# A mixture-of-experts block on one core: routing steps woven between the long steps of other token groups

## The chip, the cores and the metric

The kernel runs on 1 core of one Trainium2 chip. The metric is device microseconds of one execution, median of several runs. Engines are named as in the profile: PE (matrix multiply) with its weight load PEld, DVE (vector), ACT (scalar), POOL (GpSimd), SP (the queue that starts most transfers).

## The reference

2048 tokens of 256 values (8 batches of 256). First a cross-attention in which each token takes the best two of its allowed sets, then a mixture of 8 experts (hidden width 1024) of which each token takes two. Cut to what matters:

```python
x = x + tanh(g_xattn) * xattn(layernorm(x), ctx, ...)     # top 2 of 64 sets, softmax of the two
h = layernorm(x)
logits = h @ gate_w + gate_b                               # 8 experts
val, idx = top_k(logits, 2)
comb = softmax(val) on one_hot(idx) * alpha
for e in range(8):
    out += (gelu(h @ fc1_w[e] + fc1_b[e]) @ fc2_w[e] + fc2_b[e]) * comb[:, e]
x = x + tanh(g_ffn) * out
```

## The kernel before, in words

The tokens are 16 tiles of 128 in 4 groups g of 4 tiles (`NG`, `GT`). A first stage (attention and routing) goes over the groups; a second runs the experts over 39 tiles of up to 128 gathered tokens. Between the two stands a sort by expert:

- `add_attention(g)` (L940, DVE) adds the attention to the token rows (`x1_ready`, one count a pair of tiles) and then makes `ugate`, the sums for the gate and the row mean (`ugate_ready`). `squares(g)` (L709, ACT) makes the sums of squares, writing its unneeded squares into `xn`; `variance2(g)` (DVE) and `rsqrt(g)` (POOL, a power) make the scale `rs16`; `shift(g)` (DVE) the shift; `normalise(g)` (L721, ACT) writes the normalised rows `xn` and their f16 high part; `row_low(g)` (L974, DVE, 128x1024) the f16 low part. `keep_rows(g)` (L384, SP) then stores the rows in memory (`xrows`).
- `route(g)` (L979, DVE) makes the logits, their top two, the marks `picks`, running counts `earlier` (4 dependent adds, one a tile) and the weights `comb`; each step waits for the one before it on a semaphore. `ranks(g)` (PE) turns counts into ranks within an expert, in bank 7. `slots(g)` (L1027, DVE) turns ranks into a column and a row number, `place_f`.
- `rank_rows(g)` (L1044, DVE, 128x1024) and `column_rows(g)` (L1293 on POOL for g = 0 to 2, eight instructions `at_col` of 128x128; L1053 on DVE for g = 3) make one-hot rows `at_rank` and `at_col`. `token_table(g)` (L529, PE, 8 matmuls) multiplies them; the sum over the 4 groups in bank 1 is the table of which token sits where. `at_rank` and `at_col` are one buffer each for g = 0 to 2, so group g waits for `tokens_ps` of group g - 1; group 3 uses the space of `xn`.
- `table_units()` (L1063, DVE) sorts the experts by their counts (7 dependent steps), `first_tiles()` (L1093) makes the column numbers of the first four tiles.
- ACT copies the table (`tokens_at`, L796), PE multiplies it with the columns (L548), DVE casts the result to row numbers (`fetch_at`, L1105). POOL then gathers rows by `xrows` (L1318) once all stores have landed, SP transposes them by DMA (L401), and PE begins the experts (L575, L593). DVE goes on with the tables of all tiles (`table_tiles`, L1110 on) beside this.

All engines run in order; the order of the groups is written out by hand (DVE from L1194 to L1228, PE from L542, ACT from L775, POOL from L1305, SP from L388). On DVE it is, from L1194:

```python
shift(0); route(0); pick_sets(3); slots(0); rank_rows(0); row_low(0)
variance2(1); weigh_sets(3); add_attention(2)
shift(1); route(1); variance2(2); slots(1); rank_rows(1); row_low(1)
add_attention(3); shift(2); route(2); variance2(3); slots(2); rank_rows(2); row_low(2)
shift(3); route(3); row_low(3); slots(3); rank_rows(3); column_rows(3)
table_units(); first_tiles(); first_fetch()
```

`pick_sets(3)` and `weigh_sets(3)` are the top-two step of the attention for group 3. On PE, `for g in 1..3: ranks(g); token_table(g - 1)`, then `token_table(3)`.

Of the kernel before, what the change touches and what calls it, by code (L numbers as in the profile page):

```python
# [5 lines left out]
ALU = mybir.AluOpType  # L6
# [7 lines left out]
P = 128  # L14
# [19 lines left out]
def flamingo_block(nc, x, ctx_sets, token_sets, g_xattn, g_ffn, desc, w_q, b_q, gate_w, gate_b,  # L34
# [36 lines left out]
    with ExitStack() as stack:  # L71
# [106 lines left out]
        at_rank = [sb("at_rank", [P, GT * 2, P], F16)] * (NG - 1) + [last_rows[:, 0, :, :]]  # L178
        at_col = [sb("at_col", [P, GT * 2, P], F16)] * (NG - 1) + [last_rows[:, 1, :, :]]
# [171 lines left out]
        def _(sp):  # L351
# [53 lines left out]
        def _(pe):  # L405
# [269 lines left out]
        def _(act):  # L675
# [33 lines left out]
            def squares(g):  # L709

                if g >= 2:
                    act.wait_ge(row_ready, g - 1)
                act.wait_ge(ugate_ready, g + 1)
                for t in range(GT):
                    n = g * GT + t
                    if t % 2 == 0:
                        act.wait_ge(x1_ready, 2 * g + t // 2 + 1)
                    act.activation(xn[:, g % 2, t, :], xs[:, n, :], ACT.Square, bias=ugate[:, g, t, E:G1],  # L718
                                   accum_out=sq_sum[:, n:n + 1]).then_inc(sq_ready, 1)

            def normalise(g):  # L721
                act.wait_ge(shift_ready, g + 1)
                act.wait_ge(sq_ready, (g + 1) * GT)
                for t in range(GT):
# [52 lines left out]
            route_exp(0)  # L777
            normalise(0)
            keep_gate(3)
            set_exp(3)  # L780
# [19 lines left out]
            weights_hi(0, unit_regions(0))  # L800
# [38 lines left out]
        def _(v):  # L839
# [74 lines left out]
            def pick_sets(g):  # L914
                v.wait_ge(pair_used, 2 * g + 2)
                v.wait_ge(rs1_ready, g + 1)
                for t in range(GT):
# [3 lines left out]
                    op.then_inc(scores_read if t == GT - 1 else vec_step, 1)  # L921
                v.wait_ge(vec_step, done.up(GT - 1))
# [3 lines left out]
                v.wait_ge(vec_step, done.up(GT))  # L926
# [3 lines left out]
                for t in range(GT):  # L930
                    v.match_replace(rep[:, spot[t], :], two8[:, t, :], masked[:, t, :], CHOSEN).then_inc(vec_step, 1)
                done.up(GT)
# [7 lines left out]
            def add_attention(g):  # L940
# [7 lines left out]
                v.wait_ge(vec_step, done.up())  # L948
                for j in range(2):
                    v.wait_ge(attn_ps, 2 * g + j + 1)  # L950
                    for t in range(2):
# [5 lines left out]
                v.tensor_tensor(ugate[:, g, :, :], gates[:, :, 0:G1], scale_a[:, g, :].unsqueeze(2).to_broadcast([P, GT, G1]),  # L957
                                ALU.mult).then_inc(gate_read, 1)
                v.wait_ge(gate_read, g + 1)
                v.wait_ge(xgate_ready, g + 1)  # L960
                v.tensor_tensor(ugate[:, g, :, :], ugate[:, g, :, :], xgate[:, g, :, :], ALU.add).then_inc(ugate_ready, 1)  # L961
# [12 lines left out]
            def row_low(g):  # L974
                v.wait_ge(hi_ready, g + 1)
                v.tensor_tensor(rows[:, g, :, P:2 * P].bitcast(F16), xn[:, g % 2, :, :], rows[:, g, :, 0:P].bitcast(F16),
                                ALU.subtract).then_inc(row_ready, 1)

            def route(g):  # L979
# [5 lines left out]
                v.wait_ge(vec_step, done.up())  # L985
# [4 lines left out]
                v.wait_ge(vec_step, done.up())  # L990
                for t in range(GT):
                    v.max(gtop[:, t, :], logit[:, t, :]).then_inc(vec_step, 1)
                v.wait_ge(vec_step, done.up(GT))
                v.tensor_scalar(gneg[:, :], gtop[:, :, 0], -1.0, None, ALU.mult).then_inc(gneg_ready, 1)
                v.tensor_copy(gtwo[:, :, 0:2], gtop[:, :, 0:2]).then_inc(vec_step, 1)
                v.wait_ge(vec_step, done.up())
                for t in range(GT):
                    v.match_replace(gmark[:, t, :], gtwo[:, t, :], logit[:, t, :], CHOSEN).then_inc(vec_step, 1)
                v.wait_ge(vec_step, done.up(GT))
                v.tensor_single_scalar(picks[:, r, :], gmark[:, :, :], CHOSEN, op=ALU.is_equal).then_inc(vec_step, 1)  # L1000
                v.wait_ge(vec_step, done.up())

                def add_picks(t):
                    n = g * GT + t
                    v.tensor_tensor(earlier[:, n + 1, :], earlier[:, n, :], picks[:, n, :], ALU.add).then_inc(  # L1005
                        picks_ready if t == GT - 1 else vec_step, 1)

                add_picks(0)
                v.wait_ge(gexp_ready, g + 1)
                v.tensor_tensor(comb[:, :, :], picks[:, r, :], gexp[:, :, :], ALU.mult).then_inc(vec_step, 1)  # L1010
                v.wait_ge(vec_step, done.up(2))
                add_picks(1)
                v.tensor_reduce(gden[:, :], comb[:, :, :], AX.X, ALU.add).then_inc(vec_step, 1)
                v.wait_ge(vec_step, done.up(2))
                add_picks(2)
                v.reciprocal(gden[:, :], gden[:, :]).then_inc(vec_step, 1)
                v.wait_ge(vec_step, done.up(2))
                add_picks(3)
                v.tensor_tensor(comb[:, :, :], comb[:, :, :], gden[:, :].unsqueeze(2).to_broadcast([P, GT, E]),
                                ALU.mult).then_inc(vec_step, 1)  # L1020
                v.wait_ge(vec_step, done.up())
                v.wait_ge(picks_ready, g + 1)
                v.tensor_tensor(rows[:, g, :, W_COMB:ROW].bitcast(F32), comb[:, :, :],
                                alpha_bc[:, :].unsqueeze(1).to_broadcast([P, GT, E]), ALU.mult).then_inc(vec_step, 1)
                v.wait_ge(vec_step, done.up())

            def slots(g):  # L1027
                v.wait_ge(rank_ps, g + 1)
                v.tensor_tensor(pick_slots[:, :, :], picks[:, g * GT:(g + 1) * GT, :],
                                bank[7][:, 0:GT * E].rearrange("p (t e) -> p t e", t=GT), ALU.mult).then_inc(rank_read, 1)  # L1030
# [4 lines left out]
                v.wait_ge(vec_step, done.up(GT))  # L1035
                v.tensor_copy(slot_i[:, :].rearrange("p (t k) -> p t k", k=2), slot_f[:, :, 0:2]).then_inc(vec_step, 1)
                v.wait_ge(vec_step, done.up())
                v.tensor_single_scalar(place_i[:, 0, :], slot_i[:, :], 7, op=ALU.logical_shift_right).then_inc(vec_step, 1)
                v.tensor_single_scalar(place_i[:, 1, :], slot_i[:, :], P - 1, op=ALU.bitwise_and).then_inc(vec_step, 1)
                v.wait_ge(vec_step, done.up(2))  # L1040
                v.tensor_copy(place_f[:, g, :, :], place_i[:, :, :]).then_inc(slots_ready, 1)  # L1041
                v.wait_ge(slots_ready, g + 1)

            def rank_rows(g):  # L1044
                if 1 <= g < NG - 1:
                    v.wait_ge(tokens_ps, g)
                if g == NG - 1:
                    v.wait_ge(row_ready, g)
                v.tensor_tensor(at_rank[g][:, :, :], iota[:, :].unsqueeze(1).to_broadcast([P, GT * 2, P]),
                                place_f[:, g, 1, :].unsqueeze(2).to_broadcast([P, GT * 2, P]),  # L1050
                                ALU.is_equal).then_inc(at_rank_ready, 1)

            def column_rows(g):  # L1053
                for j in range(GT * 2):
                    n = g * GT + j // 2
                    op = v.tensor_scalar(at_col[g][:, j, :], iota[:, :], place_f[:, g, 0, j:j + 1], token[:, n:n + 1],
                                         ALU.is_equal, ALU.mult)
                op.then_inc(last_col_ready, 1)
# [4 lines left out]
            def table_units():  # L1063
                v.tensor_tensor(cnt[:, :], bank[7][:, GT * E:(GT + 1) * E], region[:, :], ALU.subtract).then_inc(vec_step, 1)
                v.wait_ge(vec_step, done.up())
                v.scalar_tensor_tensor(out=key[:, :], in0=cnt[:, :], scalar=float(E), in1=rev_e[:, :],
                                       op0=ALU.mult, op1=ALU.add).then_inc(vec_step, 1)
                v.tensor_scalar(cnt_i[:, :], cnt[:, :], float(P - 1), None, ALU.add).then_inc(vec_step, 1)
                v.wait_ge(vec_step, done.up(2))
                v.tensor_tensor(ahead, by_expert(key[:, :]), key[:, :].unsqueeze(2).to_broadcast([P, E, E]),  # L1070
                                ALU.is_gt).then_inc(vec_step, 1)
                v.tensor_single_scalar(tl_i[:, :], cnt_i[:, :], 7, op=ALU.logical_shift_right).then_inc(vec_step, 1)
                v.wait_ge(vec_step, done.up(2))
                v.tensor_reduce(place[:, :], ahead, AX.X, ALU.add).then_inc(vec_step, 1)
                v.tensor_copy(tl[:, :], tl_i[:, :]).then_inc(vec_step, 1)
                v.wait_ge(vec_step, done.up(2))
                v.tensor_tensor(at_place, by_expert(place[:, :]), iota64[:, 0:E].unsqueeze(2).to_broadcast([P, E, E]),
                                ALU.is_equal).then_inc(vec_step, 1)
                v.tensor_tensor(ahead_tl, ahead, by_expert(tl[:, :]), ALU.mult).then_inc(vec_step, 1)
                v.tensor_scalar(place_less[:, :], place[:, :], -1.0, None, ALU.add).then_inc(vec_step, 1)  # L1080
# [287 lines left out]
```

## Time and profile before

| | us |
|---|---|
| median of 3 runs (332.71 to 334.68) | 334.28 |
| the profiled execution | 334.29 |
| its span, first to last instruction | 332.2 |
| fetch_at (L1105) starts | 92.30 |
| first expert matmul (L575) starts | 100.09 |

The span is 2.1 us shorter than the execution that it comes from. Times in rows are us from the start of the span.

### The profile page before, as it was taken

How to read it: one execution, taken by the hardware profiler on the slowest of the kernel's cores; microseconds unless marked ns; L12 is line 12 of the kernel's file. 1: busy time of each engine (PE TensorE's matmuls, PEld its weight loads, DVE VectorE, ACT ScalarE, POOL GpSimd, SP SyncE). 2: the span in 40 equal slices, each digit the busy share in tenths (PEclk: the TensorE clock that was granted, in tenths of full speed). 3: DMA queues.
4: the chain of work that ended last, by engine and by line, in shares of the span. 5: the costliest groups of instructions: out<-in, count | busy, mean ns of one | idle time of the engine just before them, and what ended most of it. 6: DMA issues, size and time to landing. Idle time of an engine off the chain costs nothing. (4 is left out here: it accounts for less than half of the span.)

```text
span 332.2 us, 9315 instructions
## 1 busy us (share of the span) xinstructions
PE 266.4 (80%) x3110; PEld 247.9 (75%) x3110; DVE 208.7 (63%) x647; ACT 170.4 (51%) x478; POOL 161.3 (49%) x126
## 2 busy tenths in 40 slices
PE   2999961512208999999999999999999999989930
PEld 2998851411108899999999999989999999989920
DVE  5885779788987896567656765666564444443400
ACT  2042582565064767656765667566644444444410
POOL 5110205788261375564556454746564646462430
PEclk9995555555556999999999999999999999999975
DMA  6999999631123044535442544274444445445211
GB/s 182 360 373 380 374 377 372 227 129 65 65 48 83 19 68 78 92 63 76 83 82 51 88 75 82 52 82 82 73 76 82 71 79 70 77 61 71 31 19 15
DMA packets 47694, 40.16 MB, mean 121 GB/s; under 512 B 24113, under 2 KB 44354, under 8 KB 47650
## 3 DMA queue, kind: packets, MB, share of 16 engines
q1 hardware_dynamic: 39520, 28.85, 29.1%
q0 software_dynamic: 7488, 10.39, 20.7%
q8 instruction: 28, 0.46, 0.6%
q10 hardware_dynamic: 642, 0.33, 0.4%
q14 instruction: 16, 0.13, 0.1%
HBM read 25.07 MB, written 9.37 MB: 104 GB/s over the span
## 5 line engine op out<-in xcount | busy, mean ns | idle before, releaser
L575 PE MATMUL bank<-xTp,wreg 128*128 128x128 f16 x1872 | 155.3, 221 | 9.6 <-DMA xTp<-xs 8.0
L593 PE MATMUL bank<-wreg,rows 128*128 x936 | 150.7, 273 | 0.8 <-DVE rows L1248 0.8
L575 PEld LDWEIGHTS bank<-xTp,wreg 128*128 x1872 | 131.0, 99 | 18.6 <-DMA xTp<-xs 8.4
L813 ACT ACTIVATE rows<-bank,maskbias 128x128 f32<-128x128 f32 x312 | 89.1, 371 | 86.9 <-PE bank L575 43.6
L1326 POOL DMA_INDIRECT out_dram<-xn,add_at x39 | 76.0, 1949 | 85.0 <-ACT xn L823 53.3
L593 PEld LDWEIGHTS bank<-wreg,rows 128*128 128x128 f16 x936 | 80.6, 98 | 5.6 <-DVE rows L1248 1.3
L1246 DVE TENSOR_SCALAR rows<-rows 128x512 f16<-128x512 f32 x78 | 33.4, 428 | 64.1 <-ACT rows L813 64.1
L1318 POOL DMA_INDIRECT xs<-xrows,fetch_at x39 | 48.3, 1238 | 29.1 <-issue 11.3
L1248 DVE SCALAR_TENSOR_TENSOR rows<-rows 128x512 f16<-128x512 f32 x78 | 54.1, 693 | 2.7
L1173 DVE SCALAR_TENSOR_TENSOR wreg<-wreg (+1 forms) x16 | 36.7, 2293 | 11.4 <-ACT wreg L748 9.5
L748 ACT ACTIVATE wreg<-wreg (+1 forms) x16 | 30.7, 1921 | 5.6 <-DVE wreg L1173 3.6
L1291 POOL TENSOR_TENSOR rs<-ve,neg_half 128x4 f32<-128x4 f32 x8 | 8.3, 1033 | 45.2 <-DVE ve L851 24.9
L1299 POOL TENSOR_SCALAR at_col<-iota,place_f,token 128x128 f16<-128x128 f32 x24 | 24.0, 1011 | 1.8 <-DVE place_f L1041 1.8
L823 ACT ACTIVATE xn<-bank,maskbias 128x256 f32<-128x256 f32 x39 | 19.4, 499 | 3.3 <-PE bank L593 3.3
L427 PE MATMUL bank<-rhs_c,xTp 128*128 128x73 f32 x64 | 13.5, 396 | 0.0
L687 ACT ACTIVATE xTp<-bank 128x512 f32<-128x512 f32 x8 | 4.8, 597 | 16.4 <-PE bank L413 16.4
L427 PEld LDWEIGHTS bank<-rhs_c,xTp 128*128 128x128 f32 x64 | 13.0, 309 | 0.1
L413 PE MATMUL bank<-ident,xs 128*128 128x128 f32 x32 | 7.6, 415 | 5.9 <-DMA xs<-in_x_dram 5.9
L471 PE MATMUL bank<-picks,before 128*128 128x32 f32 x8 | 2.5, 405 | 11.4 <-DVE earlier L1005 11.4
L1237 DVE COPY maskbias<-b1T 128x8 f32 x39 | 6.9, 176 | 7.1 <-issue 5.5
L447 PEld LDWEIGHTS bank<-ctxgw,wT 64*128 64x128 f32 x32 | 8.1, 325 | 4.0 <-ACT wT L707 3.6
L718 ACT ACTIVATE xn<-xs,ugate 128x256 f32<-128x256 f32 x16 | 7.9, 497 | 6.1 <-DVE ugate L961 6.1
(195 smaller groups left out, 213.0 us busy)
## 6 DMA issues: line engine op xcount, KB each, us to landing
wreg<-in_L_ffn_fc_w_dram SPq DMA_DIRECT2D x16, 1024.0 KB, 12.7
xrows<-rows SPq DMA_DIRECT2D x4, 528.0 KB, 3.0
xs<-in_x_dram SPq DMA_DIRECT2D x4, 512.0 KB, 8.5
out_dram<-xs SPq DMA_DIRECT2D x4, 512.0 KB, 8.5
xs<-xrows,fetch_at POOLq DMA_INDIRECT x39, 3.3
xTp<-xs SPq DMA_TRANSPOSE x39, 2.7
out_dram<-xn,add_at POOLq DMA_INDIRECT x39, 4.3
ctx_sb<-in_ctx_dram SPq DMA_DIRECT2D x1, 512.0 KB, 8.6
```

The costliest lines, as they stand in the source:

```text
L427: mm = pe.matmul(bank[2 + g % 2][:, q * NR:(q + 1) * NR], xTp[:, j, t, k, :], rhs_c[:, k, :], start=(k == 0), stop=(k == KC - 1))
L575: mm = pe.matmul(put, w, xT[:, i % NX, x_part, k, :], start=(k == 0 and n == 0), stop=(k == KC - 1 and n == 2))
L593: mm = pe.matmul(yb, h, w, start=False, stop=(c == FC - 1 and n == 2))
L748: act.activation(whalf[:, bass.ds(at[1], 1), 0:UNIT].rearrange("p a n -> p (a n)"), wreg[:, bass.ds(at[0], 1), :].rearrange("p a n -> p (a ...
L813: op = act.activation(h32[i % 2][:, f * P:(f + 1) * P], bank[2 * (i % 2) + half][:, c * P:(c + 1) * P], ACT.Gelu, bias=b1cur[:, i % NX, f: ...
L823: act.activation(y_sb[:, i % 2, :], bank[ypos[i % 2]][:, 0:D], ACT.Copy, scale=wcur[:, i % NX:i % NX + 1]).then_inc(y_ready, 1)
L1173: v.scalar_tensor_tensor(out=whalf[:, bass.ds(at[1], 1), UNIT:2 * UNIT].rearrange("p a n -> p (a n)"), in0=wreg[:, bass.ds(at[0], 1), :].r ...
L1246: v.tensor_scalar(hhi[i % 2][:, c], h32[i % 2][:, c], H_SCALE, None, ALU.mult).then_inc(hi_done, 1)
L1248: v.scalar_tensor_tensor(out=hlo[i % 2][:, c], in0=h32[i % 2][:, c], scalar=H_SCALE, in1=hhi[i % 2][:, c], op0=ALU.mult, op1=ALU.subtract) ...
L1299: op = pool.tensor_scalar(at_col[g][:, j, :], iota[:, :], place_f[:, g, 0, j:j + 1], token[:, n:n + 1], ALU.is_equal, ALU.mult)
L1318: pool.indirect_dma_start(out=xg[:, i % NXG, :], out_offset=None, in_=xrows[:, :], in_offset=bass.IndirectOffsetOnAxis(ap=fetch_at[:, i:i ...
L1326: pool.indirect_dma_start(out=out[:, :], out_offset=bass.IndirectOffsetOnAxis(ap=add_at[:, i:i + 1], axis=0), in_=y_sb[:, i % 2, :], in_of ...
```

## The change

The steps of `route` and `slots` are the same instructions, but a function `beside(k)` is called after each step and may issue other work there. `rank_rows` and `row_low` are cut into four pieces of 128x256 (one a tile); `column_rows` takes a range. `slots` takes over the weights `comb` from `route`, as a second chain. Two one-hot buffers per group are laid in unused weight space and new tiles, so the waits on `tokens_ps` are gone. `table_units` is cut into 7 steps; six of them are issued inside and just ahead of `slots(3)`. In `add_attention`, `ugate` is made ahead of the second pair of rows. `squares(2)` and `squares(3)` write to PSUM, and the wait on `row_ready` moves to `normalise`. On SP, each `keep_x1(g + 2)` stands one place earlier; on ACT, `set_exp(3)` stands ahead of `normalise(0)`; the first value load of a weight region stands ahead of `weights_hi`.

```diff
+        spare = whalf[:, NU, :].rearrange("p (a j q) -> p a j q", a=4, j=GT * 2)
+        at_rank = [spare[:, g, :, :] for g in range(NG - 1)] + [last_rows[:, 0, :, :]]
+        at_col = [spare[:, 3, :, :]] + [sb(f"at_col{g}", [P, GT * 2, P], F16) for g in (1, 2)] + [last_rows[:, 1, :, :]]
...
             keep_x1(1)
+            keep_x1(2)
             keep_rows(0)
-            keep_x1(2)
+            keep_x1(3)
             keep_rows(1)
-            keep_x1(3)
...
-            for g in range(1, NG):
-                ranks(g)
-                token_table(g - 1)
-            token_table(NG - 1)
+            ranks(1)
+            ranks(2)
+            token_table(0)
+            ranks(3)
+            token_table(1)
+            token_table(2)
+            token_table(3)
...
+            def rank_rows(g, q):
+                if g == NG - 1:
+                    v.wait_ge(row_ready, g)
+                op = v.tensor_tensor(at_rank[g][:, 2 * q:2 * q + 2, :], iota[:, :].unsqueeze(1).to_broadcast([P, 2, P]),
+                                     place_f[:, g, 1, 2 * q:2 * q + 2].unsqueeze(2).to_broadcast([P, 2, P]), ALU.is_equal)
+                if q == GT - 1:
+                    op.then_inc(at_rank_ready, 1)
...
+            def route(g, beside):
...
-                v.wait_ge(vec_step, done.up())
+                at = done.up()
+                beside(1)
+                v.wait_ge(vec_step, at)
...
+            def slots(g, beside):
+                picked = picks[:, g * GT:(g + 1) * GT, :]
                 v.wait_ge(gexp_ready, g + 1)
+                v.wait_ge(picks_ready, g + 1)
+                v.tensor_tensor(comb[:, :, :], picked, gexp[:, :, :], ALU.mult).then_inc(vec_step, 1)
+                weight_at = done.up()
+                beside(0)
+                v.wait_ge(rank_ps, g + 1)
+                v.tensor_tensor(pick_slots[:, :, :], picked, bank[7][:, 0:GT * E].rearrange("p (t e) -> p t e", t=GT),
+                                ALU.mult).then_inc(rank_read, 1)
+                v.wait_ge(vec_step, weight_at)
...
+            def last_sets(k):
+                if k == 2:
+                    pick_scores(3, range(0, 2))
+                if k == 3:
+                    pick_scores(3, range(2, 4))
+                if k == 4:
+                    sets_at[0] = pick_top(3)
...
+            def rows_before(g):
+                def step(k):
+                    if k < GT:
+                        rank_rows(g - 1, k)
+                    elif k < 2 * GT:
+                        row_low(g - 1, k - GT)
+                return step
...
             shift(0)
+            route(0, last_sets)
+            add_attention(2)
+            slots(0, alone)
             weigh_sets(3)
             shift(1)
+            route(1, rows_before(1))
+            add_attention(3)
             variance2(2)
+            slots(1, alone)
+            shift(2)
+            route(2, rows_before(2))
...
             variance2(3)
+            slots(2, alone)
             shift(3)
+            route(3, rows_before(3))
+            def order_beside(k):
+                if k >= 1:
+                    v.wait_ge(vec_step, order_at[0])
+                    order_at[0] = table_units(k)
+            v.wait_ge(rank_ps, NG)
+            order_at[0] = table_units(0)
+            slots(3, order_beside)
+            for t in range(GT):
+                row_low(3, t)
+            rank_rows(3, 0)
+            v.wait_ge(vec_step, order_at[0])
+            order_at[0] = table_units(6)
+            rank_rows(3, 1)
+            rank_rows(3, 2)
+            rank_rows(3, 3)
...
+            column_rows(3, 0)
+            column_rows(3, 1)
+            column_rows(3, 2)
+            first_tiles(lambda: column_rows(3, 3))
...
+            column_rows(0, range(0, 6))
             rsqrt(2, ve2, rs16, ve2_ready, rs16_ready)
+            column_rows(0, range(6, 8))
+            column_rows(1, range(0, 3))
             rsqrt(3, ve2, rs16, ve2_ready, rs16_ready)
+            column_rows(1, range(3, 8))
+            column_rows(2, range(0, 8))
```

## Rows read from the trace of the kernel before

**Rows 1.** Windows: us, then PE, PEld, DVE, ACT, POOL busy, clock, DMA share, GB/s.

```profile
92.50:100.00 7.50, 0.00 (x0) 0.00 (x0) 6.52 (x17) 5.04 (x4) 5.70 (x4) 0.50 0.23 54
...
120.00:320.00 200.00, 196.45 (x2612) 183.51 (x2609) 114.35 (x226) 113.89 (x334) 109.61 (x71) 1.00 0.45 72
```

**Rows 2.** Timeline, all engines, 85 to 101 us: start, us, engine, line, names, count [idle before].

```profile
86.66 2.13 DVE L1056 TENSOR_SCALAR xn<-iota,place_f,token 128x128 f16<-128x128 f32 x8
88.71 0.16 DVE L1064 TENSOR_TENSOR cnt<-bank,region 128x8 f32<-128x8 f32 x1
...
88.85 1.03 PE L538 MATMUL bank<-xn 128*128 128x128 f16 x8 [2.81 <-DVE xn L1056]
...
89.92 0.28 ACT L796 ACTIVATE tokens_at<-bank 128x128 f16<-128x128 f32 x1 [6.97 <-PE bank L538]
...
92.30 0.16 DVE L1105 CAST fetch_at<-bank 128x4 uint32<-128x4 f32 x1 [0.35 <-PE bank L548]
...
93.39 1.51 POOL L1318 DMA_INDIRECT xs<-xrows,fetch_at  x1 [8.45 <-DVE fetch_at L1105]
...
100.09 5.28 PE L575 MATMUL bank<-xTp,wreg 128*128 128x128 f16 x48 [7.83 <-DMA xTp<-xs]
```

**Rows 3.** Waits of DVE, 41.1 to 92.5 us: total, times, longest.

```profile
DVE comb L1010 <- ACT gexp L734: 3.4, 3, 1.9
```

**Rows 4.** Timeline, DVE, 74.8 to 77.8 us: end of slots(2), rank_rows(2), row_low(2).

```profile
74.83 0.17 DVE L1036 CAST slot_i<-slot_f 128x8 int32<-128x8 f32 x1
75.03 0.17 DVE L1038 TENSOR_SCALAR place_i<-slot_i 128x8 int32<-128x8 int32 x1
75.11 0.17 DVE L1039 TENSOR_SCALAR place_i<-slot_i 128x8 int32<-128x8 int32 x1
...
75.52 1.22 DVE L1049 TENSOR_TENSOR at_rank<-iota,place_f 128x1024 f16<-128x1024 f32 x1
...
76.66 1.22 DVE L976 TENSOR_TENSOR rows<-xn,rows 128x1024 f16<-128x1024 f32 x1
```

**Rows 5.** Groups of DVE instructions, 41 to 100 us: busy, mean ns, idle before.

```profile
L937 DVE SCALAR_TENSOR_TENSOR pick_buf<-pick_buf 128x256 f32<-128x256 f32 x1 | 0.4, 417 | 0.0
```

**Rows 6.** Timeline, DVE: pick_sets(3); first steps of route(1 to 3); row_low(1); slots(3).

```profile
47.08 0.86 DVE L919 SCALAR_TENSOR_TENSOR pick_buf<-bank,rs,maskbias 128x64 f32<-128x64 f32 x4
...
56.20 0.19 DVE L983 TENSOR_TENSOR logit<-ugate,rs 128x32 f32<-128x32 f32 x1
...
64.83 1.22 DVE L976 TENSOR_TENSOR rows<-xn,rows 128x1024 f16<-128x1024 f32 x1
...
69.10 0.37 DVE L983 TENSOR_TENSOR logit<-ugate,rs 128x32 f32<-128x32 f32 x1
...
77.87 0.28 DVE L983 TENSOR_TENSOR logit<-ugate,rs 128x32 f32<-128x32 f32 x1
...
84.20 0.18 DVE L1029 TENSOR_TENSOR pick_slots<-picks,bank 128x32 f32<-128x32 f32 x1
```

**Rows 7.** Timeline, POOL's one-hot columns and one power; DVE's row_low(3) among them.

```profile
54.69 6.26 POOL L1299 TENSOR_SCALAR at_col<-iota,place_f,token 128x128 f16<-128x128 f32 x8
...
63.76 2.88 POOL L1299 TENSOR_SCALAR at_col<-iota,place_f,token 128x128 f16<-128x128 f32 x1 [0.89 <-DVE place_f L1041]
...
73.66 1.04 POOL L1291 TENSOR_TENSOR rs<-ve,neg_half 128x4 f32<-128x4 f32 x1 [1.48 <-DVE ve L966]
...
82.33 2.61 POOL L1299 TENSOR_SCALAR at_col<-iota,place_f,token 128x128 f16<-128x128 f32 x2
...
83.06 1.23 DVE L976 TENSOR_TENSOR rows<-xn,rows 128x1024 f16<-128x1024 f32 x1 [1.02 <-ACT rows L729]
```

**Rows 8.** Timeline, PE: first and last part of ranks(3).

```profile
81.58 0.60 PE L469 MATMUL bank<-earlier,ones 128*128 128x8 f32 x2 [6.57 <-DVE earlier L1005]
...
82.46 0.61 PE L473 MATMUL bank<-earlier,ones 128*128 128x32 f32 x2
```

**Rows 9.** DMA issues: count, KB each, median us to landing.

```profile
xrows<-rows SPq DMA_DIRECT2D x4, 528.0 KB, 3.0
```

More of the change, by code:

```diff
@@ L717, in squares @@
                         act.wait_ge(x1_ready, 2 * g + t // 2 + 1)
-                    act.activation(xn[:, g % 2, t, :], xs[:, n, :], ACT.Square, bias=ugate[:, g, t, E:G1],
+                    put = xn[:, g, t, :] if g < 2 else bank[t // 2 * 2][:, t % 2 * D:(t % 2 + 1) * D]
+                    act.activation(put, xs[:, n, :], ACT.Square, bias=ugate[:, g, t, E:G1],
                                    accum_out=sq_sum[:, n:n + 1]).then_inc(sq_ready, 1)
@@ L723, in normalise @@
                 act.wait_ge(sq_ready, (g + 1) * GT)
+                if g >= 2:
+                    act.wait_ge(row_ready, g - 1)
                 for t in range(GT):
@@ L777, in _ @@
             route_exp(0)
+            set_exp(3)
             normalise(0)
             keep_gate(3)
-            set_exp(3)
             act.wait_ge(b2_in, 16 * 2)
@@ L799, in _ @@
                 act.wait_ge(w_in[u], 16)
-            weights_hi(0, unit_regions(0))
+            first = unit_regions(0)
+            weights_hi(0, first)
             at = unit_regions(1)
@@ L912, in _, with pick_scores @@
             norm1(1)
-            def pick_sets(g):
+            def pick_scores(g, tiles):
                 v.wait_ge(pair_used, 2 * g + 2)
                 v.wait_ge(rs1_ready, g + 1)
-                for t in range(GT):
+                for t in tiles:
                     n = g * GT + t
@@ L956, in add_attention @@
                     op.then_inc(x1_ready, 1)
[L957 to L961, printed above, removed]
+                    if j == 0:
+                        v.wait_ge(gate_read, g + 1)
+                        v.wait_ge(xgate_ready, g + 1)
+                        v.tensor_tensor(ugate[:, g, :, :], ugate[:, g, :, :], xgate[:, g, :, :], ALU.add).then_inc(ugate_ready, 1)
             def variance2(g):
@@ L972, in shift, with row_low, column_rows @@
                 v.tensor_tensor(shift2[:, r], ugate[:, g, :, E], rs16[:, r], ALU.mult).then_inc(shift_ready, 1)
-            def row_low(g):
+            def row_low(g, t):
                 v.wait_ge(hi_ready, g + 1)
-                v.tensor_tensor(rows[:, g, :, P:2 * P].bitcast(F16), xn[:, g % 2, :, :], rows[:, g, :, 0:P].bitcast(F16),
-                                ALU.subtract).then_inc(row_ready, 1)
-            def route(g):
+                op = v.tensor_tensor(rows[:, g, t, P:2 * P].bitcast(F16), xn[:, g % 2, t, :],
+                                     rows[:, g, t, 0:P].bitcast(F16), ALU.subtract)
+                if t == GT - 1:
+                    op.then_inc(row_ready, 1)
+            def rank_rows(g, q):
[5 more added lines that the diff above has]
+                    op.then_inc(at_rank_ready, 1)
+            def column_rows(g, q):
+                for j in range(2 * q, 2 * q + 2):
+                    op = v.tensor_scalar(at_col[g][:, j, :], iota[:, :], place_f[:, g, 0, j:j + 1],
+                                         token[:, g * GT + q:g * GT + q + 1], ALU.is_equal, ALU.mult)
+                if q == GT - 1:
+                    op.then_inc(last_col_ready, 1)
+            def route(g, beside):
                 r = slice(g * GT, (g + 1) * GT)
@@ L1041, in slots @@
+                done.up()
+                beside(4)
+                v.wait_ge(vec_step, slot_at)
                 v.tensor_copy(place_f[:, g, :, :], place_i[:, :, :]).then_inc(slots_ready, 1)
+                v.wait_ge(vec_step, done.n)
+                beside(5)
                 v.wait_ge(slots_ready, g + 1)
[L1044 to L1058, printed above, removed]
             def by_expert(row):
                 return row.unsqueeze(1).to_broadcast([P, E, E])
[L1063 to L1080, printed above, removed]
-                v.wait_ge(vec_step, done.up(3))
-                v.tensor_tensor(at_place, at_place, by_expert(two_e[:, :]), ALU.mult).then_inc(vec_step, 1)
-                v.tensor_reduce(first_tile[:, :], ahead_tl, AX.X, ALU.add).then_inc(vec_step, 1)
-                v.tensor_tensor(follows, by_expert(place[:, :]), place_less[:, :].unsqueeze(2).to_broadcast([P, E, E]),
-                                ALU.is_equal).then_inc(vec_step, 1)
-                v.wait_ge(vec_step, done.up(3))
@@ L1193, in _, with alone @@
             v.wait_ge(vec_step, done.up())
-            shift(0)
-            route(0)
-            pick_sets(3)
-            slots(0)
-            rank_rows(0)
-            row_low(0)
-            variance2(1)
+            def last_sets(k):
+                if k == 2:
+                    pick_scores(3, range(0, 2))
+                if k == 3:
+                    pick_scores(3, range(2, 4))
+                if k == 4:
+                    sets_at[0] = pick_top(3)
+                if k == 5:
+                    v.wait_ge(vec_step, sets_at[0])
+                    sets_at[0] = pick_two()
+                if k == 6:
+                    v.wait_ge(vec_step, sets_at[0])
+                    pick_marks(range(0, 2))
+                if k == 7:
+                    pick_marks(range(2, 4))
+                if k == 8:
+                    variance2(1)
+            def rows_before(g):
[5 more added lines that the diff above has]
+                return step
+            def alone(k):
+                return
+            sets_at = [0]
+            shift(0)
+            route(0, last_sets)
+            add_attention(2)
+            slots(0, alone)
             weigh_sets(3)
-            add_attention(2)
             shift(1)
-            route(1)
+            route(1, rows_before(1))
+            add_attention(3)
             variance2(2)
-            slots(1)
-            rank_rows(1)
-            row_low(1)
+            slots(1, alone)
+            shift(2)
+            route(2, rows_before(2))
             v.wait_ge(b2_hi, 1)
@@ L1212, in _ @@
                                    op0=ALU.mult, op1=ALU.subtract).then_inc(b2_ready, 1)
-            add_attention(3)
-            shift(2)
-            route(2)
             variance2(3)
-            slots(2)
-            rank_rows(2)
-            row_low(2)
+            slots(2, alone)
             shift(3)
-            route(3)
-            row_low(3)
-            slots(3)
-            rank_rows(3)
-            column_rows(3)
-            table_units()
-            first_tiles()
+            route(3, rows_before(3))
[3 more added lines that the diff above has]
+                    order_at[0] = table_units(k)
+            order_at = [0]
+            v.wait_ge(rank_ps, NG)
+            order_at[0] = table_units(0)
+            slots(3, order_beside)
+            for t in range(GT):
+                row_low(3, t)
[5 more added lines that the diff above has]
+            rank_rows(3, 3)
+            v.wait_ge(vec_step, order_at[0])
+            column_rows(3, 0)
+            column_rows(3, 1)
+            column_rows(3, 2)
+            first_tiles(lambda: column_rows(3, 3))
             first_fetch()
```

149 lines of the change are left out of this document (96 added, 53 removed).

## The prediction

> **What bounds the kernel now.** I read the page first: PE is the busiest engine, but its digits are low between 42 and 100 us. The windows then part the run in two [rows 1]. From 120 to 320 us PE is busy 196.45 of 200 us: the experts are bound by PE, and the change touches nothing in them. From 92.5 to 100 us PE does nothing. So only the time at which the experts can start is at stake, and it should carry over to the end one to one.
>
> The timeline shows what that start hangs on [rows 2]: DVE's last one-hot columns (from 86.66) end at 88.79; PE's last part of the token table runs 88.85 to 89.88, ACT's copy 89.92 to 90.20; fetch_at starts at 92.30, POOL's gather at 93.39, the first expert matmul at 100.09. From the copy to fetch_at only one small matmul is needed, some 0.4 us; the other 1.7 us are DVE's order chain, which starts at 88.71 [rows 2], after the columns, and gives PE the column numbers. Before that DVE is the long stream: it handles the four groups in one row. Its waits on others are few; the largest is 3.4 us in three, for ACT's exponentials [rows 3]. Much of the rest is latency: a step that needs the one before starts 0.20 us after it (74.83 to 75.03), one that doesn't 0.08 (75.03 to 75.11) [rows 4]. So some 0.12 us of each dependent step is free to be filled, and long operations overlap by 0.08 too: 75.52 to 76.66 is 1.14 for an operation of 1.22 [rows 4].
>
> **A piece.** rank_rows and row_low are two calls of 1.22 us a group, four pieces each after the change. The nearest row is an operation of 128x256, 0.417 us [rows 5]; with the next one starting 0.08 before its end a piece costs 0.34, four cost 1.36 instead of 1.14. Bounds: 0.29 (a quarter of 1.14, no fixed part) and 0.46 (nothing overlaps, 0.04 of wait). I take 0.34.
>
> The Trainium skill ("VectorE: DVE Perf Modes", The DRAIN you can't avoid) says that the next operation waits for the pipe to empty and that a semaphore behind each operation costs nothing extra; by that, nothing would be gained by filling. It is the first rival's rule; the 0.08 beside the 0.20 of rows 4 speak against it here.
>
> **Group 0, up to route(1), 56.20 before [rows 6].** rank_rows(0) and row_low(0), 2 x 1.14 = 2.28, move behind this point, into route(1). pick_sets(3) ran alone from 47.08 [rows 6] for 2.6 us, to slots(0); now its 18 instructions lie in the gaps of route(0) and in the wait for the exponentials, of which the longest, 1.9 us, was here [rows 3]. I count the whole 2.6 as hidden. slots as two chains side by side fills five steps of 0.12: 0.6. Together 5.5: route(1) starts at 50.7. The moved set_exp(3) puts normalise(0) on ACT some 1 us later; row_low(0) needs it only halfway into route(1), which covers that. If the cover failed, 1 us.
>
> **Groups 1 and 2.** New route with 8 pieces: 8 x 0.34 = 2.7, plus its own steps at issue distance, which I count as 2.0 (8 match instructions and 4 maxima near 1.0, the last two adds dependent at 0.2 each, seven steps near 0.1): 4.7. POOL's at_col run at the same time, and DVE's small steps show it: the first step of route takes 0.19 where no at_col of POOL delays it and 0.28 or 0.37 where one does [rows 6]. I add 0.7 a route: 5.4. slots is 1.55 with shift. Group 1 was 56.20 to 66.05 (end of row_low(1)) = 9.85 [rows 6], now 5.4 + 1.55 = 6.95, since add_attention(3) stands between and covers ranks(1): 2.9 less. Group 2 was 69.10 [rows 6] to 77.88, the end of row_low(2) [rows 4], = 8.8, now 5.4 + 1.55 + 0.9 of wait for ranks(2), which nothing covers: 7.85, so 0.9 less. route(3): 77.87 [rows 6] - 5.5 - 2.9 - 0.9 = 68.6.
>
> **Group 3 to fetch_at.** route(3) ends at 68.6 + 5.4 = 74.0. Before, row_low(3) stood in front of slots(3) and ran while PE made the ranks, 81.58 to 83.07 [rows 8]; now DVE waits the whole 1.5 for them: 75.5. That is a new wait, and everything left on DVE is behind it. slots(3) with 12 order instructions in its gaps: 31 issues at 0.1, 3.1: 78.6. row_low(3) and rank_rows(3): 2 x 1.36, and the last order step 0.14: 81.5. The columns of group 3 take 2.05 (86.66 to 88.71 [rows 2]), the six small operations of first_tiles 0.6: 84.2. The columns' numbers are then ready ahead of the table, so fetch_at follows the last at_col by table 1.09, copy 0.32 and 0.4: 86.0.
>
> POOL has its own sum to the same point. A column instruction costs 0.78 undisturbed (6.26 for 8 [rows 7]). One that met rank_rows and row_low took 2.88, that is 2.1 more, and it came free only as both had ended [rows 7]. Eight pieces block 2.7 of a route at least; where they follow one another without a gap POOL gets nothing in between, so I take 3.0, with 3.3 as the upper value. Start: slots(0) ends 0.5 before route(1) (weigh_sets lies between), 50.2, plus 0.89 of reaction [rows 7]: 51.1. Six columns 4.7 + 3.0, power 1.04 [rows 7]: 59.8. DVE needs that for shift(2) at 50.7 + 6.95 + 2.45 for add_attention(3) = 60.1, so it fits by 0.3. Five columns 3.9 + 3.0 + 1.04: 67.8, needed at 68.5. Thirteen columns 10.1 + 3.0 + 2.4 beside row_low(3) and rank_rows(3): 83.3. token_table(2) then 1.04, token_table(3) 1.04, then 0.7: 86.1. The two sums end together. For collisions between DVE's last columns and POOL's I add 0.4: fetch_at at 86.5, 5.8 earlier than 92.30.
>
> **What costs nothing.** Rows in memory: the last store starts at the end of row_low(3), about 80, and lands 3.0 later [rows 9], 83; the gather is due at 86.5 + 1.1. SP's earlier keep_x1 lie between stores that have time. squares to PSUM, the earlier ugate and the freed buffers act on ACT, PE and POOL ahead of their due times as laid out above; bounds 0 and 1 us either way. weights_hi starts 0.7 after the copy instead of at 92.24, ahead of DVE's use. From fetch_at on everything shifts.
>
> **Sum.** 334.29 (the profiled execution, span 332.2 and 2.1 around it; the median is 334.28) - 5.8 = **328.5 us**. By itself this case lies between 326.0 (both contention terms halved) and 331.0 (pieces at 0.40, POOL stalls 3.3, no fill in group 0's last step).
>
> **Rivals.**
> - *Nothing collides*: without the 0.7 a route and with POOL in time DVE alone decides; 3 x 0.7 and the 0.4 come back: 326.0. For it: many at_col ran at 0.78 beside DVE's small steps [rows 7]. Against: 0.28 and 0.37 [rows 6].
> - *Latency isn't hidden*: 32 pieces at 0.46 are 14.7 against 8 x 1.14 = 9.1; the 5.6 lost eat the gain: 334.1. Against it: 0.08 between independent steps [rows 4].
> - *POOL is shut out for whole routes* of 5.4, 2.4 more each: 7.2 later on POOL, whose powers then hold shift(2) and shift(3): 335.7. For it: 2.88 [rows 7]. Against: maxima and match steps leave gaps of 0.3 and 0.6 between pieces.
> - *DVE's pieces wait for POOL* (the slower side): if each of the 32 pieces finds a column instruction in flight and waits on average half of its 0.78, that is 12.5 us: 328.5 + 12.5 = 341. From 0.18 a piece the gain is gone, from 0.29 it is over 1% slower. Against: row_low(3) began at 83.06 among running columns and took 1.23, its undisturbed 1.22, while two columns took 2.61 instead of 1.56: POOL waited, not DVE [rows 7]. The Trainium skill ("SBUF — State Buffer", Who interferes with whom) says of an operation with two SBUF inputs and a GpSimd one that the first to issue holds the shared port for its whole length and the other blocks fully; by that this rival would be the likely case, and rows 7 show only one side of it.
> - *The start comes earlier but the experts don't follow* (rows land late, or the weights): half the gain, 331.4.
>
> **Chances.** The forecast 0.60, nothing collides 0.14, latency 0.09, POOL shut out 0.08, the start not followed 0.04, pieces wait 0.05. About 1% (3.3 us) is what a measurement of this kernel can tell; faster needs under 330.9. The forecast's own upper end touches that (0.01 of it above): faster 0.59 + 0.14 = 0.73; same 0.01 + 0.09 + 0.08 + 0.04 = 0.22; slower 0.05. The range of 8 in 10 reaches from 325.0 (rival one and 1 us for the edits priced at nothing) to 334.0; it leaves out the shut-out POOL, the waiting pieces and about half of the latency case, 0.17.
>
> **What would show it.** In the profile after: fetch_at near 86.5 and the first L575 matmul near 94.3; between matmul start and end no change. Pieces of 128x256 near 0.42, starts 0.43 apart within route; routes of 5.4; a wait of DVE for ranks of about 1.5 ahead of slots(3) and 0.9 in slots(2); at_col with mean near 1.2 on POOL, ending with DVE's last columns. Pieces of over 0.6, or a DVE that waits for rs, would show the rivals. The forecast is wrong if route(1) starts after 53, or if fetch_at comes early and the first matmul doesn't.

## The result, and the profile after

The changed kernel takes 323.13 us (median of 10 runs) against 333.14 us (10 runs) of the kernel before: a ratio of 0.9686, 95% interval 0.9643 to 0.9728. The ratio is taken from the fast runs alone, as some executions fall into a slower state, and so differs a little from the quotient of the two medians. The forecast was 328.5 with a range from 325.0: the sign was right, the gain was 10 us and not 5.8, and the time lies below the range. The profiled execution took 322.94 us, its span 321.1.

The timeline of the kernel after, from the end of DVE's part to the first matmuls of both expert layers (columns as in [rows 2]):

```profile
76.33 1.62 DVE L1015 TENSOR_SCALAR xn<-iota,place_f,token 128x128 f16<-128x128 f32 x6
...
78.39 0.58 DVE L1015 TENSOR_SCALAR xn<-iota,place_f,token 128x128 f16<-128x128 f32 x2
...
80.10 0.28 ACT L805 ACTIVATE tokens_at<-bank 128x128 f16<-128x128 f32 x1 [10.15 <-PE bank L540]
...
80.66 0.16 DVE L1168 CAST fetch_at<-bank 128x4 uint32<-128x4 f32 x1 [1.69 <-PE bank L553]
...
87.63 5.18 PE L580 MATMUL bank<-xTp,wreg 128*128 128x128 f16 x48 [7.01 <-DMA xTp<-xs]
...
96.05 0.50 PE L598 MATMUL bank<-wreg,rows 128*128 x3 [0.91 <-DVE rows L1354]
```

fetch_at starts at 80.66 instead of 92.30 [rows 2], 11.6 earlier. From it to the end of the span it is 240.4 us, and was 239.9 (332.2 - 92.30): the gain is carried over but for 0.5. The first matmul comes 6.97 behind fetch_at instead of 7.79, and this part is not kept: the first matmul of the second layer stands 15.39 behind fetch_at, and stood 15.34 behind it before (107.64), since its operands come from DVE's stream. So fetch_at is the point to read, not the first matmul.

DVE alone: the first steps and pieces of route(1) and two rows of its end, the first steps of route(2) and route(3), and the wait for ranks(3):

```profile
48.35 0.18 DVE L1026 TENSOR_TENSOR logit<-ugate,rs 128x32 f32<-128x32 f32 x1
48.46 0.51 DVE L1008 TENSOR_TENSOR wreg<-iota,place_f 128x256 f16<-128x256 f32 x1
48.89 0.18 DVE L1033 TENSOR_TENSOR logit<-logit,gb_bc 128x32 f32<-128x32 f32 x1
48.99 0.41 DVE L1008 TENSOR_TENSOR wreg<-iota,place_f 128x256 f16<-128x256 f32 x1
49.33 0.36 DVE L1039 MAX8 gtop<-logit 128x8 f32<-128x8 f32 x4
...
52.33 0.41 DVE L999 TENSOR_TENSOR rows<-xn,rows 128x256 f16<-128x256 f32 x1
52.67 0.35 DVE L1059 TENSOR_TENSOR earlier<-earlier,picks 128x8 f32<-128x8 f32 x2
...
56.87 0.19 DVE L1026 TENSOR_TENSOR logit<-ugate,rs 128x32 f32<-128x32 f32 x1
...
64.27 0.26 DVE L1026 TENSOR_TENSOR logit<-ugate,rs 128x32 f32<-128x32 f32 x1
...
70.49 0.17 DVE L1118 TENSOR_TENSOR cnt<-bank,region 128x8 f32<-128x8 f32 x1 [1.58 <-PE bank L475]
```

A step and a piece (128x256, a quarter of rank_rows or row_low) alternate with no gap: a piece of 0.41 starts 0.10 behind a step and the next step 0.34 behind the piece. route(1) lasts from 48.35 to 53.02, 4.67 us; the three woven routes take 4.67, 4.59 and 4.63. POOL beside them, one-hot columns and powers:

```profile
47.95 6.35 POOL L1403 TENSOR_SCALAR wreg<-iota,place_f,token 128x128 f16<-128x128 f32 x6 [3.21 <-DVE place_f L1107]
55.44 1.04 POOL L1397 TENSOR_TENSOR rs<-ve,neg_half 128x4 f32<-128x4 f32 x1 [1.14 <-DVE ve L989]
56.48 1.86 POOL L1403 TENSOR_SCALAR wreg<-iota,place_f,token 128x128 f16<-128x128 f32 x2
58.32 3.65 POOL L1403 TENSOR_SCALAR at_col<-iota,place_f,token 128x128 f16<-128x128 f32 x3
62.19 1.04 POOL L1397 TENSOR_TENSOR rs<-ve,neg_half 128x4 f32<-128x4 f32 x1 [0.22 <-DVE ve L989]
63.23 12.58 POOL L1403 TENSOR_SCALAR at_col<-iota,place_f,token 128x128 f16<-128x128 f32 x13
```

Six, two, three and thirteen columns make 24 in 24.4 us, 1.02 each; in the kernel before the 24 took 24.0, so the weave itself cost POOL little. The last ends at 75.81, DVE's last columns at 78.97: POOL is not the bound, and it is POOL that waits for DVE ahead of the powers for groups 2 and 3 (1.14 and 0.22). The waits of DVE from route(0) to fetch_at (total, times, longest):

```profile
DVE fetch_at L1168 <- PE bank L553: 1.7, 1, 1.7
DVE cnt L1118 <- PE bank L475: 1.6, 1, 1.6
DVE den L967 <- PE bank L449: 0.4, 1, 0.4
DVE pick_slots L1074 <- PE bank L475: 0.4, 1, 0.4
```

The 3.4 us for ACT's exponentials [rows 3] are gone; new are the 1.6 for ranks(3) ahead of slots(3).

**Two parts of the 11.6.** The first step of route(0) after, and then before, there with the first running count (`earlier`) of each of the four routes:

```profile
39.46 0.19 DVE L1026 TENSOR_TENSOR logit<-ugate,rs 128x32 f32<-128x32 f32 x1
```

```profile
41.64 0.19 DVE L983 TENSOR_TENSOR logit<-ugate,rs 128x32 f32<-128x32 f32 x1
...
43.67 0.17 DVE L1005 TENSOR_TENSOR earlier<-earlier,picks 128x8 f32<-128x8 f32 x1
...
58.68 0.37 DVE L1005 TENSOR_TENSOR earlier<-earlier,picks 128x8 f32<-128x8 f32 x1
...
71.50 0.17 DVE L1005 TENSOR_TENSOR earlier<-earlier,picks 128x8 f32<-128x8 f32 x1
...
80.09 0.37 DVE L1005 TENSOR_TENSOR earlier<-earlier,picks 128x8 f32<-128x8 f32 x1
```

From the first step of route(0) to fetch_at the stretch is 50.66 before (41.64 to 92.30) and 41.20 after (39.46 to 80.66): 9.46 less. The other 2.2 us lie ahead of route(0), where hardly anything was changed. This stretch is the measure in all that follows. A copy of either kernel repeats it within 0.15 us, while whole times of one kernel spread over several.

### The profile page after: what moved, and what is told of

The parts are those of the page before. It is cut to its first block, busy times and chain, and to the rows that moved or that the text cites. A ratio compares the mean times of both kernels' runs of the same rounds, so it can differ in the third digit from the quotient of the medians.

```text
span 321.1 us, 9329 instructions
## 1 busy us (share of the span) xinstructions
PE 264.0 (82%) x3110; PEld 245.8 (77%) x3110; DVE 203.1 (63%) x671; ACT 170.3 (53%) x478; POOL 162.9 (51%) x126
## 2 busy tenths in 40 slices
DMA packets 47695, 40.16 MB, mean 125 GB/s; under 512 B 24113, under 2 KB 44354, under 8 KB 47650
## 4 chain that ended last, share of the span: by engine, by line
DMA 53%; DVE 14%; issue 14%; PE 12%; DVEq 1%; ACT 1%; POOL 0%; POOLq 0%; ACTq 0%
DMA out_dram<-xn,add_at 52%; PE bank L429 4%; PE bank L415 2%; DVE rows L999 2%; PE bank L458 2%; DMA xs<-in_x_dram 2%; PE bank L449 1%; DVE wreg L1008 1%; DVE wreg L1236 1%; DVE xs L978 1%; DVE rows L1354 1%; DVE rows L1352 1%; PE bank L494 1%; DVE xn L1015 1%; ACT wreg L757 1%
## 5 line engine op out<-in xcount | busy, mean ns | idle before, releaser
L1433 POOL DMA_INDIRECT out_dram<-xn,add_at x39 | 78.1, 2004 | 83.3 <-ACT xn L833 56.3
L1425 POOL DMA_INDIRECT xs<-xrows,fetch_at x39 | 47.3, 1212 | 27.5 <-issue 11.3
L1403 POOL TENSOR_SCALAR at_col<-iota,place_f,token 128x128 f16<-128x128 f32 x16 | 16.2, 1027 | 0.0
L429 PE MATMUL bank<-rhs_c,xTp 128*128 128x73 f32 x64 | 13.0, 385 | 0.0
L429 PEld LDWEIGHTS bank<-rhs_c,xTp 128*128 128x128 f32 x64 | 12.3, 296 | 0.1
L415 PE MATMUL bank<-ident,xs 128*128 128x128 f32 x32 | 6.9, 384 | 5.8 <-DMA xs<-in_x_dram 5.8
L592 PE MATMUL bank<-b_split,sel 128*128 128x256 f16 x39 | 10.6, 273 | 0.3 <-DVE wreg L1236 0.3
L415 PEld LDWEIGHTS bank<-ident,xs 128*128 128x128 f32 x32 | 5.9, 209 | 5.9 <-issue 5.8
```

The lines of the kernel that those rows point to most:

```text
L415: mm = pe.transpose(bank[j][:, (t * KC + k) * P:(t * KC + k + 1) * P], xs[:, g * GT + 2 * j + t, k * P:(k + 1) * P], ident[:, :])
L429: mm = pe.matmul(bank[2 + g % 2][:, q * NR:(q + 1) * NR], xTp[:, j, t, k, :], rhs_c[:, k, :], start=(k == 0), stop=(k == KC - 1))
L1425: pool.indirect_dma_start(out=xg[:, i % NXG, :], out_offset=None, in_=xrows[:, :], in_offset=bass.IndirectOffsetOnAxis(ap=fetch_at[:, i:i ...
L1433: pool.indirect_dma_start(out=out[:, :], out_offset=bass.IndirectOffsetOnAxis(ap=add_at[:, i:i + 1], axis=0), in_=y_sb[:, i % 2, :], in_of ...
```

## The experiments

**Both kernels again** (no edit). 

> The changed kernel once more, for a second profile. The stretch from the first step of route(0) to fetch_at was 50.7 us before the change and 41.2 after it; in the same two profiles route(0) began at 41.6 and at 39.5. Theory A (the vector engine's own stream sets the stretch, and the 2.2 us ahead of route(0) are PE's speed in that one execution): the stretch is 41.2 within 0.3 again, the start of route(0) falls anywhere from 39.4 to 41.7. Theory B (the small edits in add_attention make route(0) begin earlier): the start is 39.5 within 0.3 again.

> The kernel before once more, for a second profile. Theory A (PE's speed ahead of 25 us differs between executions of one kernel): the stretch from route(0) to fetch_at is 50.7 within 0.3, route(0) begins anywhere from 39.4 to 41.7. Theory B (the small edits set the start): it begins at 41.6 within 0.3.

The changed kernel's second profile, route(0) and fetch_at:

```profile
41.17 0.19 DVE L1026 TENSOR_TENSOR logit<-ugate,rs 128x32 f32<-128x32 f32 x1
...
82.36 0.16 DVE L1168 CAST fetch_at<-bank 128x4 uint32<-128x4 f32 x1 [1.69 <-PE bank L553]
```

The same two rows of the kernel before:

```profile
41.22 0.19 DVE L983 TENSOR_TENSOR logit<-ugate,rs 128x32 f32<-128x32 f32 x1
...
91.73 0.16 DVE L1105 CAST fetch_at<-bank 128x4 uint32<-128x4 f32 x1 [0.35 <-PE bank L548]
```

The stretch is 41.19 again, and 50.51 (41.22 to 91.73) in the kernel before; but the changed kernel now begins route(0) at 41.17, not 39.46. Theory A holds: the start is not the change's. The run e11 below, the kernel before with an edit that lies behind route(0), began it at 39.27. PE's windows (us, PE busy with its count, granted clock, DMA share, GB/s) show what goes with it, here of the first profile after and then of the run e2 below, whose route(0) begins at 36.34:

```profile
20.00:25.00 5.00, 4.20 (x35) 0.93 1.06 370
25.00:30.00 5.00, 5.00 (x27) 0.50 1.06 375
```

```profile
20.00:25.00 5.00, 4.20 (x37) 1.00 1.07 373
25.00:30.00 5.00, 4.20 (x39) 1.00 1.06 376
30.00:36.00 6.00, 4.64 (x39) 0.94 1.07 378
```

The granted clock falls from full (2.4 GHz) to half (1.2 GHz) in the middle of this stage, in the first profile while PE was busy 14.2 of the 15 us up to 25, and in e2 only after 35. At full clock the 16 matmuls of L429 that follow took 2.01 us (e2, from 25.90), at half 3.69 (the first profile after, from 26.91). Over all thirteen profiles the order is a rough one: the eight in which the clock falls first, between 21 and 24 us, begin route(0) at 40.9 to 41.6, the four in which it falls next, up to 25, at 39.2 to 39.5, and e2 at 36.3; among the first eight a later fall brings no earlier start. The two repeated profiles, which begin alike (41.17 and 41.22), took 324.26 and 333.61 us: 9.35 less for the change alone, in a like pair. Timed in this series the ratio of e1 was 0.9745 (0.9643 to 0.9847), too wide to add anything.

**Rows behind the route** (e2).

```diff
-            route(1, rows_before(1))
+            route(1, alone)
+            for k in range(2 * GT):
+                rows_before(1)(k)
```

and so for groups 2 and 3.

> rank_rows and row_low of the group before run in the same eight pieces, but behind each route instead of between its steps. If steps hide their latency behind pieces (theory A): a route alone takes 2.9 us (its steps 0.12 later each) and eight pieces 2.7, together 0.9 to 1.0 more than the 4.6 of the woven route, three times; the pieces now cover the waits for ranks(2) and ranks(3), 2.0 us, so the stretch from route(0) to fetch_at is 42.1, against 41.2. If nothing was hidden (rival): a route with its pieces takes 4.6 as before and the covered waits make the stretch shorter, 39.2.

Measured: stretch 42.88, with routes alone of 3.49, 3.21 and 3.21 and no wait for ranks(2) or ranks(3) left. Here route(3)'s last steps and what follows, DVE:

```profile
64.88 0.19 DVE L1053 TENSOR_SCALAR picks<-gmark 128x32 f32<-128x32 f32 x1
65.10 1.07 DVE L1059 TENSOR_TENSOR earlier<-earlier,picks 128x8 f32<-128x8 f32 x4
66.09 1.59 DVE L1008 TENSOR_TENSOR wreg<-iota,place_f 128x256 f16<-128x256 f32 x4
67.61 1.51 DVE L999 TENSOR_TENSOR rows<-xn,rows 128x256 f16<-128x256 f32 x4
69.04 0.15 DVE L1118 TENSOR_TENSOR cnt<-bank,region 128x8 f32<-128x8 f32 x1
```

The four dependent adds cost 1.07 in a row, near 0.25 each. Weaving is worth 1.7 us although it uncovers 2.0 us of waits: the latency is hidden. I had the size 0.8 low, since the bare steps took 0.3 to 0.6 more a route than counted. Weaving is in fact worth somewhat more: the clock fell late in this profile, and the part from route(0) to route(1), which the edit does not touch, is 8.38 instead of 8.89, without DVE's wait of 0.4 for PE ahead of `den`. From route(1) to fetch_at it is 34.50 against 32.31, 2.2 more. The whole time, 325.97, has a ratio of 0.9844 (0.9749 to 0.994) to the kernel before.

**The order last** (e3): `slots(3, alone)`, and all seven steps of `table_units` behind `column_rows(3, 3)`.

> The expert order (7 steps) goes back behind the last columns; all else as in the changed kernel. By my forecast, which counted 1.7 us of gain from taking the order off the path at the end, fetch_at comes 1.7 later: stretch 42.9. By the vector engine's sum (theory A): slots(3) loses twelve instructions, 1.4 us, and 0.6 more between the last columns, and the chain adds 1.9 behind them: stretch 41.1, no change within 0.3.

Measured: 40.97, so theory A. The end of DVE's stream:

```profile
78.86 0.15 DVE L1118 TENSOR_TENSOR cnt<-bank,region 128x8 f32<-128x8 f32 x1
...
81.00 0.22 DVE L1146 TENSOR_REDUCE order_f<-ctx_sb 128x8 f32<-128x64 f32 x1
...
81.46 0.27 DVE L1157 TENSOR_SCALAR is_col<-iota_t,col_first,iota_p 128x4 f16<-128x4 f32 x1
...
82.08 0.16 DVE L1168 CAST fetch_at<-bank 128x4 uint32<-128x4 f32 x1 [0.23 <-PE bank L553]
```

At the end the chain runs while PE makes the table and ACT the copy, where DVE otherwise idles (1.69 ahead of fetch_at); ahead of the columns it takes DVE's time instead. Moving it brings nothing to fetch_at. The same part put alone into the kernel before (e11: order beside `slots(3)`, last step ahead of `column_rows(3)`, and `first_tiles` in its new order):

> The kernel before with one part of the change alone: the expert order beside slots(3), and its last step ahead of the last columns. By my forecast's 1.7 us: stretch 49.0. By the vector engine's sum (theory A): the twelve instructions cost 0.8 in slots(3) net of the steps they fill, the chain's 1.9 behind the columns shrinks to 0.2: stretch 49.9 to 50.1, 0.6 to 0.8 less.

Measured: 49.84, 0.8 less than the first profile before and 0.7 less than the second, as theory A had it, not 1.7.

**Few columns** (e4): of POOL's eight columns a group only the last is made, 3 of 24. The other columns are zero, and ACT copies column numbers in place of the token table, so the experts get other rows than the reference's; only the time up to fetch_at is read.

```diff
+                    if j < GT * 2 - 1:
+                        continue
```

> POOL makes only the last one-hot column of each group (3 instructions instead of 24); the other columns are zero, and the token table is replaced by column numbers, so each tile gathers the first 128 tokens: the computation behind the gather is another one. If POOL's columns cost the vector engine 0.7 us a route, as I forecast (rival): routes take 3.9 instead of 4.6 and the stretch is at most 39.1. If POOL yields (theory A): routes stay at 4.5 to 4.6, only a few short steps of 0.25 to 0.27 become 0.17, and the stretch is 40.4 to 41.2.

Measured: 40.44, routes 4.45, 4.44 and 4.55. The 21 columns left out cost DVE 0.76 us over the stretch. Pieces take the same with and without them (groups of DVE, 47 to 81 us, of e4; the kernel after has 418 and 419 ns for these two, over the same window):

```profile
L999 DVE TENSOR_TENSOR rows<-xn,rows 128x256 f16<-128x256 f32 x16 | 6.4, 419 | 0.0
L1008 DVE TENSOR_TENSOR wreg<-iota,place_f 128x256 f16<-128x256 f32 x12 | 5.0, 415 | 0.0
```

**Three more columns** (e8): columns 0 to 2 of group 2 made twice, the extra ones into an unused tile.

> POOL makes three more columns for group 2, into an unused tile. In the profile after its last column ends at 75.8 while the last group's columns end at 79.0. Theory A (POOL has 2.2 us of room): three more at 0.8 to 1.0 take 2.4 to 3.0, fetch_at comes 0.2 to 0.8 later, stretch 41.4 to 42.0, and routes are unchanged at 4.6. If POOL sets the end (rival, my forecast's second sum): 2.4 to 3.0 later, 43.6 to 44.2.

Measured: 41.71; POOL ends at 80.22, counted from route(0) 2.8 later than in the kernel after, and 0.5 of that shows. POOL had room, some 2.3 us.

**Uncut rows** (e7): `rank_rows` and `row_low` of groups 0 to 2 whole, behind the first and the fifth step.

> rank_rows and row_low of groups 0 to 2 run uncut, one operation of 1.14 us behind the first and one behind the fifth step of the next route. If pieces pay by hiding steps (theory A): each route saves 0.44 of cutting and pays six exposed steps of 0.12: 0.3 more a route, 4.9, and the stretch is 42.1. If cutting was only a cost (rival): 4.2 a route, stretch 39.9.

Measured: 42.09, routes 4.97, 4.89 and 4.94. Cutting pays 0.9 us by the latency that it hides.

**One buffer** (e9): shared `at_rank` and `at_col` with their waits on `tokens_ps`, PE in the order `ranks(g)`, `token_table(g - 1)`.

> One buffer each for at_rank and at_col of groups 0 to 2, as before the change, with the waits on the token table and PE's order that go with it; the weave stays. Theory A (own buffers are what lets rank_rows(g) stand inside route(g + 1)): the first piece of rank_rows(1) waits for POOL's columns of group 0 and token_table(0), 2 to 3 us, that of rank_rows(2) for the columns of group 1, 4 to 5 us; stretch 47 to 49. If the buffers don't matter (rival, the weave alone brings the gain): 41.2.

Measured: 47.09. DVE's waits:

```profile
DVE at_rank L1009 <- PE bank L539: 5.9, 2, 3.8
```

That is the whole difference of 5.9: without buffers of their own the rows wait in the next route for the table of the group before.

**Squares in xn** (e10): `squares(2)` and `squares(3)` write to `xn` again, behind `row_ready`.

> squares(2) and squares(3) write into xn again and wait for row_low two groups back, as before the change. Theory A: squares(3) starts 2 us later, behind row_low(1) in route(2), and POOL's power for group 3 and shift(3) follow 1.0 to 1.6 later: stretch 42.2 to 42.8. If that edit is idle (my forecast priced it at nothing): 41.2.

Measured: 43.35, more than expected; DVE waits 1.4 for the squares ahead of variance2(3) and 0.9 in two for the exponentials queued behind them on ACT. An edit that I had priced at nothing carries 2.15 us.

**Fill the wait** (e6), a version built on these:

```diff
-            route(2, rows_before(2))
+            route(2, rows_before(2, 7))
+            row_low(1, 3)
...
-            route(3, rows_before(3))
+            route(3, rows_before(3, GT))
+            for t in range(GT):
+                row_low(2, t)
```

> The four pieces of row_low(2) move out of route(3) into the wait for ranks(3), and the last piece of row_low(1) out of route(2) into the wait for ranks(2). The profile after has the vector engine idle there for 1.6 and 0.4 us. Theory A: route(3) takes 3.7 to 3.8 instead of 4.6 (four pieces of 0.34 less, four exposed steps of 0.12 more), route(2) 0.2 less, the waits are filled: the stretch is 40.1, against 41.2; the whole 1.1 us less, too little for the timing to be sure of. If POOL's columns set the end (rival), the stretch stays 41.2.

Measured: stretch 40.16, routes 4.38 and 3.80. The pieces now stand where DVE was idle:

```profile
68.32 0.92 DVE L1059 TENSOR_TENSOR earlier<-earlier,picks 128x8 f32<-128x8 f32 x4
69.16 1.42 DVE L999 TENSOR_TENSOR rows<-xn,rows 128x256 f16<-128x256 f32 x4
70.81 0.17 DVE L1118 TENSOR_TENSOR cnt<-bank,region 128x8 f32<-128x8 f32 x1 [0.24 <-PE bank L475]
```

It takes 322.64 us (6 runs), 0.9672 of the kernel before (0.964 to 0.9703). That beats the kernel before; against the changed kernel (0.9686) only the stretch, 1.0 less, tells them apart, not the times.

## Why the prediction was wrong, step by step

- *DVE's stream up to fetch_at sets the time, one to one*: right, but for 0.5 us.
- *A piece costs 0.34, latencies are filled*: right (0.34 to the next step; e2, e7). The rival that latency isn't hidden falls. The Trainium skill ("VectorE: DVE Perf Modes", The DRAIN you can't avoid) does not stand on that rival's side as a whole: beside the wait for the pipe to empty, the same section says that a next operation which is not held starts earlier. With that half this case agrees: a piece starts 0.10 behind a step that it doesn't need, a dependent step 0.20 behind [rows 4].
- *Group 0*: 9.1 us from route(0) to route(1), measured 8.9, with a wait of 0.4 for PE in it (`den`) that the sum did not have.
- *The term of 0.7 a route for collisions with POOL's columns* is the step that failed. Routes took 4.6, the 4.7 of the sum without it, not 5.4: 2.3 us over three routes. 21 of POOL's 24 columns cost DVE 0.76 over the whole stretch, and a route without them takes 4.45 to 4.55 (e4). I had read the slower steps of [rows 6] as a price on every route. They do not carry it: the step of 0.19 at 56.20 ran beside columns too (POOL from 54.69 for 6.26, [rows 7]), and from first step to first running count route(1) to route(3) took 2.48, 2.40 and 2.22 before, against 2.03 for route(0), beside which no column ran. Up to that count even the routes before lost 0.2 to 0.45. The 0.4 for collisions of the last columns went the same way, and slots(3) with the order took 2.8, not 3.1. Further, b_split and variance2(3) now cover part of the wait for ranks(2), 0.4 instead of 0.9. From route(0) the forecast was 44.9, measured 41.2.
- *The two sums end together*: wrong. POOL's last column ends 3.2 us ahead of DVE's (75.8 against 79.0) where the sums had 0.9 (83.3 against 84.2), and e8 shows some 2.3 of room. The columns took 1.02, where my 3.0 of blocking a route made it 1.25 in the mean.
- *DVE's pieces wait for POOL*: no. Pieces of row_low take 0.418 beside columns and 0.419 without, those of rank_rows 0.419 and 0.415 (e4); the columns, 0.78 at their best [rows 7], pay with 1.02. Of the Trainium skill's rule ("SBUF — State Buffer", Who interferes with whom), that whichever issues first blocks the other, these runs show the one side, POOL's loss of 0.24 a column, and little of the other.
- *The wait for ranks(3)*, 1.5: 1.58.
- *The order chain*: naming 1.7 us as the path's was a misreading. Ahead of the columns the chain takes DVE's time, at the end it mostly fills a wait, so its place makes little difference (e3). My own sum did count its issues, so the forecast lost little by it.
- *What costs nothing*: squares to PSUM was worth 2.15 (e10). The forecast assumed it in time, without seeing that it carried part of the gain.
- *Nothing collides*, the rival at 326.0 with a chance of 0.14, was nearest, and still high: a like pair gives 9.35 less, 324.9 from the 334.29 that the sum starts at. So of the 5.4 us between 328.5 and 323.13, 3.55 are the gain that was sized too low. Another 1.15 are the start of the sum: 334.29 was one execution, the median of three runs 334.28, and that of ten is 333.14. The last 0.65, 10.0 against 9.35, is less than the interval of the ratio can tell; whether PE's clock has part in it stays open.

## What to carry to other kernels

Where one engine runs a long list of short dependent steps, count starts, not durations: put independent work of two to three step lengths between them, and give it buffers that let it stand there. Price contention by a run without the other side before you add it to every stage. Before you take a chain off the end of a path, see what its engine would do there instead; a wait that stays (here for ranks(3)) is where the next piece belongs.

## What was not expected of the hardware

The half-speed clock begins at a different time in each execution, between 21 and 36 us, with PE at work. In profiles of kernels that are the same up to there the routing's start lay between 36.3 us (e2, the latest fall) and 41.2 (e1). And DVE and POOL, beside each other, did not share the loss: 0.76 us for DVE (21 columns, e4), 5.7 us for POOL (24 columns at 1.02 instead of 0.78), nearly all of which it lost in the kernel before too (24.0 us for the 24).
